# Two FFN tiles of gate and up inside the last attention pair, dequantisation dealt 8, 8, 8, 3, and pair 1's activations fetched in the prologue

**Profiler page.** The page is one execution under the profiler, slowest core; times in us unless marked ns, Lnnn a source line. Parts: engine busy times, 40 slices in busy tenths (PEclk is TensorE's granted clock), DMA queues, the critical chain, the costliest instruction groups (busy, mean ns, idle before and its releaser), DMA issues.

```text
span 589.6 us, 8428 instructions
## 1 busy us (share of the span) xinstructions
PE 551.1 (93%) x3113; PEld 478.4 (81%) x3113; DVE 359.2 (61%) x701; ACT 264.0 (45%) x708; POOL 136.0 (23%) x199
## 2 busy tenths in 40 slices
PE   7998689999989999999999997888899999999997
PEld 7888679988978988988879985666788887888885
DVE  4686299966499876599685699777234432311112
ACT  3664246754466663467744564635223221111110
POOL 1000346520355531365321456310000000000000
PEclk9998979999999999999999999889799999999999
DMA  8944966732957624947816966624333200300001
GB/s 238 266 185 179 373 227 217 263 107 86 328 197 250 233 82 152 324 163 235 257 54 202 358 200 219 194 86 139 111 108 107 63 14 0 143 0 1 0 1 71
DMA packets 38551, 94.87 MB, mean 161 GB/s; under 512 B 4393, under 2 KB 14651, under 8 KB 36079
## 3 DMA queue, kind: packets, MB, share of 16 engines
q1 hardware_dynamic: 32494, 53.83, 28.1%
q10 hardware_dynamic: 2160, 23.59, 11.1%
q0 software_dynamic: 3856, 16.91, 8.3%
HBM read 75.32 MB, written 19.07 MB: 160 GB/s over the span
## 4 chain that ended last, share of the span: by engine, by line
PE 75%; DVE 13%; DMA 7%; ACT 3%; issue 1%; SPq 0%; DVEq 0%
PE ps_ring L1028 16%; PE ps_scores L1011 10%; PE ps_ring L1011 10%; PE ps_ring L1130 9%; PE ps_ring L1117 7%; PE ps_pt L1169 5%; PE ps_scores L1097 5%; PE ps_ring L1169 5%; DMA xin<-in_x_dram 5%; PE ps_pt L1105 3%; DVE pT L904 2%; DVE oT L879 1%; DMA xin<-in_ctx_dram 1%; PE ps_ring L1066 1%; PE ps_ring L1068 1%
## 5 line engine op out<-in xcount | busy, mean ns | idle before, releaser
L505 POOL TENSOR_SCALAR probs<-probs,rsums 128x256 f32<-128x256 f32 x128 | 59.7, 480 | 129.4 <-DVE rsums L870 76.7
L1028 PE MATMUL ps_ring<-hT,wqT 128*128 128x256 f32 x576 | 78.2, 289 | 1.7 <-DVE wqT L731 1.7
L1028 PEld LDWEIGHTS ps_ring<-hT,wqT 128*128 128x128 f32 x576 | 73.4, 194 | 3.4 <-DVE wqT L731 2.1
L1117 PE MATMUL ps_ring<-pT,v_sb 128*96 128x512 f32 x192 | 53.6, 417 | 23.4 <-DVE pT L904 23.4
L1130 PE MATMUL ps_ring<-woT,oT 128*128 128x512 f32 x288 | 74.3, 404 | 0.0
L1130 PEld LDWEIGHTS ps_ring<-woT,oT 128*128 128x128 f32 x288 | 55.9, 197 | 12.8
L628 ACT ACTIVATE probs<-ps_scores,negmax 128x256 f32<-128x256 f32 x128 | 58.4, 468 | 11.3 <-DVE negmax L865 11.3
L1011 PE MATMUL ps_scores<-x2T,wgu 128*128 128x512 f32 (+1 forms) x264 | 62.4, 391 | 0.0
L1011 PE MATMUL ps_ring<-x2T,wgu 128*128 128x512 f32 (+1 forms) x264 | 61.7, 389 | 0.0
L526 POOL TENSOR_TENSOR dq_q<-dq_q,dq_t 128x688 f32<-128x688 f32 (+2 forms) x27 | 41.0, 1519 | 86.1 <-DVE dq_q L797 86.1
L1117 PEld LDWEIGHTS ps_ring<-pT,v_sb 128*96 128x96 f32 x192 | 30.7, 169 | 36.4 <-issue 20.1
(11 more groups left out here) (111 smaller groups left out, 932.9 us busy)
## 6 DMA issues: line engine op xcount, KB each, us to landing
woT<-wo_scratch ACTq DMA_DIRECT2D x15, 1536.0 KB, 7.7
wo_scratch<-woT SPq DMA_DIRECT2D x4, 1536.0 KB, 6.8
wgu_scratch<-dq_q SPq DMA_DIRECT2D x16, 344.0 KB, 2.5
st_gu<-wgu_scratch SPq DMA_DIRECT2D x20, 256.0 KB, 3.8
wo_raw<-in_L_xattn_Wo_dram SPq DMA_DIRECT2D x1, 3072.0 KB, 19.8
dq_q<-_L_ffn_gate_qweight_dram SPq DMA_DIRECT2D x8, 344.0 KB, 4.4
dq_q<-in_L_ffn_up_qweight_dram SPq DMA_DIRECT2D x8, 344.0 KB, 3.8
dq_q<-_L_ffn_down_qweight_dram SPq DMA_DIRECT2D x10, 256.0 KB, 3.4
```

Of the source, the lines that this page charges most:

```text
L505: op = nc.gpsimd.tensor_scalar(probs[:, u % 2, h], probs[:, u % 2, h], rsums[:, u % 2, h:h + 1], 1.0, ALU.mult, ALU.mult)
L1028: op = nc.tensor.matmul(dst, stationary(a, c), moving(b, c), start=(c == 0 and n == 0), stop=(c == DC - 1 and n == len(PASSES) - 1))
L1117: op = nc.tensor.matmul(bank[0:HD], v_sb[:, pa, block_, kv * HD:(kv + 1) * HD], pT[:, pb, t], start=(t == 0 and n == 0), stop=(t == 1 and ...
```

**Starting point.**

| what | value |
|---|---|
| median of 3 runs | 588.77 us (588.7 to 590.68) |
| the profiled execution | 591.46 us, span 589.6 us |
| TensorE busy | 551.1 us, 93% of the span |
| VectorE, ScalarE, GpSimd busy | 359.2 us (61%), 264.0 us (45%), 136.0 us (23%) |
| chain that ended last, by engine | PE 75%, DVE 13%, DMA 7%, ACT 3% |
| TensorE waiting for VectorE's split of the probabilities (line 904), whole span | 23.4 us, the longest 7.4 us |

**Task.**

```python
def xattn(latents, context, Wq, Wk, Wv, Wo):          # 16 heads, 4 KV heads, HD = 96
    hidden = concat([context, latents], axis=1)       # (8, 256, 512)
    q, k, v = latents @ Wq.T, hidden @ Wk.T, hidden @ Wv.T
    attn = softmax(q @ k / sqrt(HD))                  # 4 query heads share a KV head
    return (attn @ v) @ Wo.T

def dequant(qweight, scales, qzeros, g_idx):          # 8 numbers of 4 bits in a word
    return (w4 - (z4[g_idx] + 1)) * scales[g_idx]

def ffn(x, gate, up, down):                           # 512 -> 1376 -> 512
    Wg, Wu, Wd = dequant(*gate), dequant(*up), dequant(*down)
    return (silu(x @ Wg) * (x @ Wu)) @ Wd

x = x + tanh(g_xattn) * xattn(layernorm(x), ctx_4096, Wq, Wk, Wv, Wo)
x = x + tanh(g_ffn) * ffn(layernorm(x), gate, up, down)
```

**Modification.** The lists of steps, the dealing of the blocks, and the places of some buffers change. The blocks are numbered through from 0 to 26, the pairs take 8, 8, 8 and 3 of them, and the first block of a pair stands ahead of the split of V3 (in the last pair all three stand between the splits of V). The loads of pair 1's x and ctx are issued in the prologue, once H3 is transposed, and the small loads of scales and zeros ahead of Wo's. In the last pair, `X0` to `X3` come earlier; `g0 u0 g1 u1` are the gate and up products of tiles 0 and 1 in the ring's banks, evacuated raw by ScalarE; `h`, `w`, `m` are the SiLU product, the split of the down weights and the split of the hidden tile; `G` and `U` are now tile 2. The down products of tiles 0 and 1 run right after the pair.

```diff
 PRO_STEPS = """
-    k0 H0 H1 H2 H3 k1 K0 k2 K1 q0 K2 q1 Q0.0 q2 Q0.1 v0 Q0.2 v1 v2 q3 q4 q5 Q1.0
-    q6 q7 Q1.1 q8 q9 q10 q11 o6 o7 o8 o9 o10 o11 Q1.2 z S8 E8 R8 o0 o1 o2 Z S9 o3 o4 o5 E9""".split()
+    k0 H0 H1 H2 H3 k1 K0 k2 K1 q0 K2 q1 Q0.0 q2 Q0.1 v0 Q0.2 v1 v2 q3 q4 q5 z Q1.0
+    q6 q7 Z Q1.1 q8 q9 q10 q11 o6 o7 o8 o9 o10 o11 Q1.2 S8 E8 R8 o0 o1 o2 S9 o3 o4 o5 E9""".split()
 PAIR_STEPS = """
-    V0 V1 R1 V2 V3 L
-    P0 Q2.0 S2 D0 O0 A E2 R2 Q2.1
+    V0 V1 R1 V2 D0 V3 L
+    P0 Q2.0 S2 D1 O0 A E2 R2 Q2.1
...
-    P6 K0 K1 D6 K2 O6 P7 Y5 O7 S8 Y6 Q1.0 E8 Q1.1 Y7 R8 Q1.2 S9 E9""".split()
+    P6 K0 K1 D7 K2 O6 P7 Y5 O7 S8 Y6 Q1.0 E8 Q1.1 Y7 R8 Q1.2 S9 E9""".split()
 LAST_STEPS = """
-    V0 V1 R1 V2 V3
-    P0 Q2.0 S2 D0 O0 E2 R2 Q2.1
-    P1 Q2.2 S3 D1 O1 E3 Y0 R3 N0
-    P2 Q3.0 Q3.1 S4 D2 O2 E4 Y1 R4 T0
-    P3 Q3.2 S5 D3 O3 E5 Y2 R5 N1
-    P4 S6 D4 O4 E6 Y3 R6 T1 N2
-    P5 S7 O5 E7 R7 Y4 X0 X1 D5 T2
-    P6 W0 X2 X3 O6 Y5 P7 G W1 O7 Y6 U X4 X5 Y7""".split()
+    V0 V1 R1 D0 V2 D1 V3 D2
+    P0 Q2.0 S2 O0 E2 R2 Q2.1 N0
+    P1 Q2.2 S3 O1 E3 Y0 R3 N1 T0
+    P2 Q3.0 Q3.1 Q3.2 S4 O2 E4 Y1 R4 T1
+    P3 X0 X1 S5 O3 E5 Y2 R5 X2 X3 W0
+    P4 S6 g0 O4 E6 Y3 R6 W1
+    P5 S7 u0 O5 E7 Y4 R7 N2
+    P6 g1 O6 Y5 W2 T2 P7 u1 h0 O7 w0 m0 Y6 X4 G h1 w1 X5 Y7 U m1 W3""".split()
+GU_EARLY = 2
...
+BLOCKS_IN = (8, 8, 8, 3)
+FIRST_BLOCK = tuple(sum(BLOCKS_IN[:i]) for i in range(PAIRS))
+def quant_block(g):
+    if g < 4 * DC:
+        return (("gate", "up")[g // 2 % 2], g % 2, g // 4, P)
+    t = g - 4 * DC
+    return ("down", 0, t, P if t < NT - 1 else LAST_N)
...
+            sp.wait_ge(ring_full, pro.done("H3"))
+            load_next(0)
...
             # VectorE
+                    if step[0] in "gu":
+                        dve.wait_ge(gu_raw, 2 * n + 1 + (step[0] == "u"))
+                        dve.sem_inc(ring_free, 1)
+                    elif step[0] == "h":
+                        dve.wait_ge(gu_raw, 2 * n + 2)
+                        dve.wait_ge(silu_done, n + 1)
+                        nc.vector.tensor_tensor(silu[:, n], res_a[:, n], silu[:, n], ALU.mult).then_inc(h_done, 1)
+                    elif step[0] == "m":
+                        hidden_low(n)
+                    elif step[0] == "w":
+                        split_d(n)
...
             # TensorE
+                    elif step[0] in "gu":
+                        bank = open_slot(step)
+                        pe.wait_ge(ring_free, ring.done("X3"))
+                        pe.wait_ge(gu_low, int(step[1]) + 1)
+                        gate_or_up_product(bank, 0, int(step[1]), int(step[0] == "u")).then_inc(ring_full, 1)
                     elif step in ("G", "U"):
-                        gate_or_up(0, 0, int(step == "U"))
+                        gate_or_up(0, GU_EARLY, int(step == "U"))
...
+            down_tile(0, 0)
+            down_tile(0, 1)
+            for m in range(EARLY, BATCH):
+                transpose_x(m)
+            down_tile(0, GU_EARLY)
+            for at in range(GU_EARLY + 1, 2 * NT):
+                for mat in range(2):
+                    gate_or_up(at // NT, at % NT, mat)
+                if at > GU_EARLY + 1:
+                    down_tile((at - 1) // NT, (at - 1) % NT)
```

More of the change, by code:

```diff
@@ L99, in ring_jobs @@
 def ring_jobs(steps):
-    return [s for s in steps if s[0] in "VQHKOYXkvqo"]
+    return [s for s in steps if s[0] in "VQHKOYXkvqogu"]
 def split_jobs(steps):
-    return [s for s in ring_jobs(steps) if s[0] != "Y"]
+    return [s for s in ring_jobs(steps) if s[0] not in "Ygu"]
 ATT_JOBS = sum(len(ring_jobs(steps_of(i))) for i in range(-1, PAIRS))
@@ L143, in last_on @@
     return max(n + 1 for n in range(ATT_JOBS) if n % RING in banks)
[L146 to L158, removed]
+BLOCKS_IN = (8, 8, 8, 3)
+FIRST_BLOCK = tuple(sum(BLOCKS_IN[:i]) for i in range(PAIRS))
+BLOCKS = sum(BLOCKS_IN)
+def quant_block(g):
[3 more added lines that the diff above has]
+    return ("down", 0, t, P if t < NT - 1 else LAST_N)
 ZROWS = GATE_GROUPS * ZB
@@ L243, in build, with gu_tiles @@
         ffn = ExitStack()
-        wgu_tiles = [sbuf(ffn, f"wgu{n}", [P, 2, 2, DC, P], F32R) for n in range(7)]
+        def gu_tiles(first, past):
+            return [sbuf(ffn, f"wgu{n}", [P, 2, 2, DC, P], F32R) for n in range(first, past)]
+        x2T = [sbuf(ffn, "x2T0", [P, 2, DC, 4 * TOK], F32R)]
+        wgu_tiles = gu_tiles(0, 4)
+        wgu10 = sbuf(ffn, "wgu10", [P, 2, 2, DC, P], F32R)
         res_b = sbuf(ffn, "res_b", [P, 2, D])
@@ L249, in build @@
         st_d = sbuf(ffn, "st_d", [P, 2, D])
-        wgu_tiles.append(sbuf(ffn, "wgu7", [P, 2, 2, DC, P], F32R))
+        wgu_tiles += gu_tiles(4, 5)
         res_a = sbuf(ffn, "res_a", [P, 2, D])
         st_gu = sbuf(ffn, "st_gu", [P, 2, 2, DC, P])
-        x2T = sbuf(ffn, "x2T", [P, 2, DC, BATCH * TOK], F32R)
+        x2T.append(sbuf(ffn, "x2T1", [P, 2, DC, 4 * TOK], F32R))
+        wgu_tiles += gu_tiles(5, 7)
         wd = sbuf(ffn, "wd", [P, NT, 2, D], F32R)
-        wgu_tiles += [sbuf(ffn, f"wgu{n}", [P, 2, 2, DC, P], F32R) for n in range(8, NT)]
+        wgu_tiles += gu_tiles(7, 10) + [wgu10]
         res = [res_a[:, 0], res_a[:, 1], res_b[:, 0], res_b[:, 1]]
@@ L315, in x_bank, with x2T_cols @@
         def x_bank(m):
-            return ps_ring[:, tail_ring.bank(f"X{m}") if m < EARLY else m - EARLY + 2]
+            return ps_ring[:, tail_ring.bank(f"X{m}") if m < EARLY else m - EARLY]
+        def x2T_cols(m, part):
+            return x2T[m // 4][:, part, :, m % 4 * P:(m % 4 + 1) * P]
         def in_rows(src, i):
@@ L367, in _, with store_wo, load_next @@
             sp.dma_start(table_d[:, 0, :], down[1]).then_inc(table_out, 16)
-            store_wo(2, wo_stored[0])
-            store_wo(3, wo_stored[1])
+            sp.dma_start(wo_raw[:], Wo.rearrange("(b p) e -> p b e", p=P)).then_inc(wo_in, 16)
+            sp.dma_start(xres[:], in_rows(x, 0)).then_inc(xres_in, 16)
+            pro = Ring(-1)
+            def store_wo(kv, done):
+                sp.wait_ge(ring_free, pro.done(f"o{kv * QT + QT - 1}"))
+                sp.dma_start(wo_scratch[kv], woT[kv % 2][:].bitcast(F32)).then_inc(done, 16)
+            def load_next(i):
+                sp.dma_start(xin[:, 0:2, :], in_rows(x, i + 1)).then_inc(x_in, 16)
+                sp.dma_start(xin[:, 2:4, :], in_rows(ctx, i + 1)).then_inc(ctx_in, 16)
+            sp.wait_ge(ring_full, pro.done("H3"))
+            load_next(0)
             sp.wait_ge(z_chain, 2)
@@ L374, in _, with raw_block, store_block @@
             sp.dma_start(table_d[:, 1, :], zeros[2 * ZROWS:2 * ZROWS + DOWN_GROUPS, 0:D]).then_inc(table_out, 16)
-            def raw_block(i, last, k):
-                name, cb, t, rows = dequant_blocks(i, last)[k]
+            def raw_block(g):
+                name, cb, t, rows = quant_block(g)
                 qw = quant[name][0]
                 width, cols = (NB, INTER) if name != "down" else (D, D)
-                if k >= 2:
-                    sp.wait_ge(w_out, i * (BLOCKS_PER_PAIR * 16) + (k - 1) * 16)
+                if g >= 2:
+                    sp.wait_ge(w_out, 16 * (g - 1))
                 src = bass.AP(qw.tensor, t * (P // PACK * cols) + cb * NB, [[cols, rows // PACK], [0, PACK], [1, width]])
[L384 to L393, removed]
+                sp.dma_start(dq_q[0:rows, g % 2, 0:width], src).then_inc(q_in[g % 2], 16)
+            def store_block(g):
+                name, cb, t, rows = quant_block(g)
+                sp.wait_ge(w_ready, g + 1)
                 if name == "down":
-                    dst = wd_scratch[bass.ds(t * P, rows)]
-                    sp.dma_start(dst, dq_q[0:rows, k % 2, 0:D].bitcast(F32)).then_inc(w_out, 16)
+                    dst = wd_scratch[t * P:t * P + rows]
+                    sp.dma_start(dst, dq_q[0:rows, g % 2, 0:D].bitcast(F32)).then_inc(w_out, 16)
                 else:
                     dst = wgu_scratch[("gate", "up").index(name)].rearrange("c p n -> (c p) n")
-                    sp.dma_start(dst[bass.ds(t * P, P), cb * NB:(cb + 1) * NB], dq_q[:, k % 2].bitcast(F32)).then_inc(w_out, 16)
+                    sp.dma_start(dst[t * P:(t + 1) * P, cb * NB:(cb + 1) * NB], dq_q[:, g % 2].bitcast(F32)).then_inc(w_out, 16)
+            raw_block(0)
+            raw_block(1)
+            for kv, stored in ((2, wo_stored[0]), (3, wo_stored[1]), (0, wo_there[0]), (1, wo_there[1])):
+                store_wo(kv, stored)
             def load_gu(n):
@@ L413, in load_d, with body @@
                 sp.dma_start(st_d[0:w, n % 2], wd_scratch[n * P:n * P + w]).then_inc(stage_d_in[n % 2], 16)
-            def body(i, last):
+            def body(i):
                 ring = Ring(i)
-                blocks = len(dequant_blocks(i, last))
+                last = i == PAIRS - 1
                 if last:
@@ L421, in body @@
                         sp.dma_start(x1n[:, 2 * k:2 * k + 2], x1_scratch[2 * k:2 * k + 2].rearrange("m p d -> p m d")).then_inc(x1_in[k], 16)
```

(202 more changed lines are left out.)

85 lines of the change are left out of this document (25 added, 60 removed).

**Effect.** Slower: a run takes 1.8% more time than it did.

The changed kernel takes 600.64 us (median of 4 runs, 598.06 to 602.27) against 589.72 us before: 1.0181 times the time, 95% interval 1.0137 to 1.0225. It is slower by 10.9 us. The profiled execution took 600.2 us, with a span of 598.4 us; TensorE is busy 549.1 us of it (before 551.1), so it does the same work; the span is 8.8 us longer, and TensorE is idle for 10.8 us more of it (49.3 against 38.5 us).

A forecast was written before the change was run, and what follows sets the result against it. TensorE was taken to bound the kernel, with its work unchanged and only holes filled. The terms 4 + 8 - 2 + 1.5 = 11.5 us gave a forecast of 577 us, 567 to 586 in 8 of 10 cases.

The forecast's parts named there:

- The blocks at the last pair's start: Last pair's start: three dequantisation blocks back to back, the third needing its buffer back and another gather; minus 2 us.
- The forecast of a slower ending: Both pair starts stall VectorE some 10 us and added splits delay the last attention units: about 594 us; slower: 0.07.
- Filling the end of the last pair: Four stretches of the last pair: 8 of TensorE's 12 us idle filled, as three blocks leave and 48 matmuls enter.
- 1.5 us of clock: Last pair, where the clock stood at 0.67 to 0.83: it returns 1 to 2 us, summed as 1.5.
- Pair 0's start: Start of pair 0: VectorE waits until 67 to 70 us instead of 73.85; 4 of 7.4 us counted as won.

**Why the prediction was wrong.**

The kernel is slower, by 10.9 us, because the last pair's three dequantisation blocks were put back to back ahead of the first attention product. TensorE stands still for 16.1 us there while VectorE waits, in its order, for the second block's gather (10.84 us) and the third block's raw load (6.43 us), ahead of the split that TensorE needs. With these three blocks put back among the attention units, and nothing else changed, the kernel takes 583.92 us instead of 600.64.

- **The blocks at the last pair's start, counted as a loss of 2 us.** This is the step that failed. The forecast named the right mechanism (the third block needs its buffer back and another gather), took 2 us for it and gave no rows for that. There are two buffers, so the third block waits for a serial chain: the first is rescaled (1.3 us), stored (12.1 us), and only then the third is loaded (3.4 us), 16.8 us together. The kernel before had this chain too, but spread over attention units of 7.7 to 9.7 us each, with TensorE's work between. Between the last scores ahead of the blocks and the first behind them the kernel lost 17.2 us against before, instead of 2.
- **The transfers' times were not those of the old page.** A store of a down block took a median of 3.2 us before; the first block's store took 12.12 us. The same moment holds the pair's bulk loads: 1.5 MB of x1n (the input of the FFN's layer norm) and 1 MB of gate and up tiles on SyncE's queue, 1.5 MB of woT (the weights of the output projection) on ScalarE's. The 1 MB was not there before: the change moved it from behind the pair's fourth block (365.2 us) to the pair's start (329.1 us), and the forecast did not count it. With SyncE's bulk loads issued behind the chain, the store took 6.96 us, the longest wait 11.3 us and the kernel 595.18 us. So these loads are about 5 us of the stall, and the trace shows where: SyncE took 5.81 us to issue the store behind them, and 0.33 us without them. The gather still held VectorE 9.53 us beside the woT load. The Trainium skill, "DMA: Bandwidth & Descriptors", section "Issuing engines are not separate DMA queues", says that transfers started by different engines run on the same 16 DMA engines and interleave; that fits a gather of GpSimd that stays slow beside a load of ScalarE, though no run here took the woT load away.
- **The forecast of a slower ending had the right cause and too low a price.** It spoke of stalls on gathers and buffers at both pair starts, some 10 us together, gave 594 us and a chance of 0.07. The stall at the last pair's start alone was larger. Its other condition, that the added splits delay the last attention units, was not needed: with the three blocks put back among the units and all the splits kept, TensorE's longest wait in and after the pair was 2.1 us.
- **Filling the end of the last pair, counted as 8 us and 1.5 us of clock.** The two together held; the clock's share was not measured by itself. With the three blocks back among the units, the kernel won 10.7 us from the last pair's start to the end (3.6 us behind at its start, 7.1 us ahead at the end), and the changed kernel 12.6 us after the stall. Over 80 us of the pair (340 to 420 us before, 360 to 440 us in the changed kernel, where the pair begins 21 us later) TensorE idled 13.5 us before and 5.7 us after the change; the granted clock had stood at 0.67 to 0.83 in four of the eight stretches of 10 us, and now does so in one. The added splits on VectorE did not undo it.
- **Pair 0's start, counted as a win of 4 us.** The forecast had VectorE wait for the gather until 67 to 70 us instead of for x until 73.85; it waited until 70.59. The size was right and it was not kept. From the end of the prologue to the first unit of pair 0 the kernel won 3.6 us. In this profile the reordered prologue had cost 1.6 us before it; in the profiles of the variants with the same prologue it lay within 0.5 us of before. After it pairs 1 and 2 took back the win: behind each pair's early block the next block's gather is issued into the pair's loads, and it held VectorE 3.50 us in pair 1 and 1.83 us in pair 2, where the kernel lost 3.7 and 1.3 us. The change entered the last pair 4.2 us behind. The forecast looked at the gather in pair 0 only.
- **The early block in pairs 0 to 2.** With no block ahead of V's last split in any pair the kernel takes 582.25 us, 1.7 us less than the 583.92 us with the last pair alone put right, and the intervals of the two overlap. That edit removed the waits for the gathers and brought waits for x of 3.15 and 2.67 us, because it also put the eighth block at the pair's end, where its store holds up SyncE ahead of the load of x. So what the early block costs, and what the eighth block costs, is not shown.

In sum, from the profiles: 4.2 us lost before the last pair, 17.2 us lost at its start, 12.6 us won from there to the end, 8.8 us lost over the span. The forecast was 4 won, 2 lost, 9.5 won.

What stays open: how the remaining 11.3 us of the stall divide between the woT load and the chain's own steps, how the last pair's win divides between the early tiles and the blocks that left it, and the price of the early and of the eighth block in pairs 0 to 2.

**What to carry to other kernels.**

Work that needs gathers, a round trip through memory and a double buffer can fill idle time of an in-order engine if enough other work stands between its blocks. Here the round trip of a buffer (rescale, store, load) took 16.8 us beside the bulk loads: with the blocks 10 to 12 us apart, and so 21 us between the two that share a buffer, nothing waited for them; back to back, the third block cost a whole round trip. Distances between these were not tried. Price such work by the transfers as they run at that moment, beside the bulk loads of the same stage, and not by the median over the whole profile. And look at what stands behind it in the engine's order: one split that TensorE needs, placed behind such a block, turns an idle-time filler into the critical path.

**What the runs showed that I had not expected.**

- The same kind of transfer varied more than threefold with what ran beside it: the first block's store (256 KB) took 12.12 us behind the pair's loads and 6.96 us with SyncE's part of them later; with the blocks spread out, the median of two such stores was 3.5 us.
- TensorE's granted clock stood at 0.50, half of full speed, through the stretch in which it executed nothing (340 to 350 us) and was back at 1.00 from 360 us. The first six attention products of 512 columns after the stall took 2.86 us; the same six took 1.40 us at full clock later in the pair (at 372.54 us).
- Moving a block from a pair's start to its end took away one wait and brought another of nearly the same length, through a different engine's order: VectorE waited 3.50 us for a gather in pair 1 with the block at the start, and 3.15 us for x with a block at the end, because SyncE stood at that block's store before it issued x.
